# Attention with the values held in 32-column strips of TensorE and a transposed output, in a block of adapter projections, attention and routed experts

## What was changed

The tile of the values gets zeros: for two heads it holds the 16 columns of the first, 16 columns of zeros, and the 16 columns of the second. A head's values are now the stationary operand, 32 columns wide (the 16 of the head and 16 zeros, on the side of its neighbour), and the transposed probabilities stream, 128 columns. Two heads accumulate in one strip of 32 rows of the bank; the four matmuls of a group go to two strips in turn. The result is `o` transposed and not yet normalised; VectorE copies 64 rows of it to `oT` for each group. The row sums come from exp, with `accum_out`. VectorE takes their reciprocals, each repeated 16 times, into a 128 x 256 tile; TensorE transposes that tile where it transposed `o`, and VectorE multiplies it into `oT`. The copy of `oT` on ScalarE is gone. The memset of the ones becomes one of the zeros.

```diff
--- before.py
+++ after.py
@@ -105,12 +105,11 @@
         qT = sb("qT", [128, C, S])
         kT = sb("kT", [128, C, S])
         kM = sb("kM", [128, C, CH, S])
-        vaug = [sb(f"vaug{i}", [S, NH, HD + 1]) for i in range(2)]
+        vpad = [sb(f"vpad{i}", [S, NH // 2, 3, HD]) for i in range(2)]
         P = sb("P", [S, G, GH, S])
         nmax = sb("nmax", [S, G, GH])
         PT = [sb(f"PT{i}", [S, GH, S]) for i in range(2)]
-        rsum = sb("rsum", [S, 2, GH])
-        o = sb("o", [S, NH, HD])
+        rsum = sb("rsum", [S, NH])
         oT = sb("oT", [128, C, S])
         xb = sb("xb", [S, H])
         x1 = [sb(f"x1_{i}", [S, H]) for i in range(2)]
@@ -136,6 +135,7 @@
 
         We = sb("We", [128, E * WE])
         be = sb("be", [128, E * BE])
+        rinv = x2T[:].rearrange("p c t -> p (c t)")
         table = kM[:].rearrange("p c h t -> p (c h t)")[:, 0:TK * 256].rearrange("c (k p two) -> c k p two", k=TK, two=2)
         zrow = xb
         scratch = sb("scratch", [128, 1])
@@ -195,7 +195,7 @@
         s_zeros = sem("zeros_written")
         s_tinit = sem("table_init_stored")
         names = ("xa_ready xa_done h_ready h_done q_ready q_done k_ready k_done v_ready v_done scores_ready "
-                 "km_done mask_done max_done exp_done pt_ready pt_done pv_ready rsum_done norm_done oT_ready oT_done "
+                 "km_done mask_done max_done exp_done pt_ready pt_done pv_ready evac_done rinv_done rinvT_ready oT_done "
                  "x1_ready x1_done x1T_ready x1T_done x2_ready x2_done x2T_ready x2T_done lg_ready lg_done "
                  "xb_done top_done topi_done topf_done onehot_done sel_done rank_ready rank_done prod_done "
                  "slotrow_done dtop_done etop_done esum_done einv_done "
@@ -445,14 +445,6 @@
             keep_busy(11, zeros[:, 0:128], zeros)
             pe.wait_ge(s_first, 32)
 
-            def t_o(b):
-                wait(pe, z["norm_done"], b * G + G)
-                wait(pe, z["lg_done"], b)
-                of = o[:].rearrange("q h d -> q (h d)")
-                for c in range(C):
-                    m = pe.transpose(M[0][:, c * S:(c + 1) * S], of[:, c * 128:(c + 1) * 128], ident[:])
-                m.then_inc(z["oT_ready"], 1)
-
             def t_wo(b):
                 wait(pe, z["oT_done"], b + 1)
                 wait(pe, z["rank_done"], b)
@@ -497,8 +489,8 @@
 
             def p_xa(b, par, half):
                 wait(pe, s_early[par], (half + 1) * 48)
+                wait(pe, z["lg_done"], b - 2)
                 wait(pe, z["oT_done"], b - 1)
-                wait(pe, z["lg_done"], b - 2)
                 for c in range(C):
                     m = pe.matmul(M[0][0:RANK, 0:S], AT[par][:, c, :], xT[par][:, c, :], start=(c == 0), stop=(c == C - 1))
                 m.then_inc(z["xa_ready"], 1)
@@ -538,7 +530,7 @@
 
             def transp(b, g):
                 wait(pe, z["exp_done"], b * G + (g + 1))
-                wait(pe, z["norm_done"], b * G + (g - 1))
+                wait(pe, z["evac_done"], b * G + (g - 1))
                 for n in range(GH):
                     m = pe.transpose(PB[g % 2][:, n * S:(n + 1) * S], P[:, g, n, :], ident[:])
                 m.then_inc(z["pt_ready"], 1)
@@ -546,10 +538,21 @@
             def pv(b, g, par):
                 wait(pe, z["pt_done"], b * G + (g + 1))
                 wait(pe, z["v_done"], b + 1)
-                for n in range(GH):
-                    m = pe.matmul(PB[g % 2][:, n * (HD + 1):(n + 1) * (HD + 1)], PT[g % 2][:, n, :],
-                                  vaug[par][:, g * GH + n, :], start=True, stop=True)
+                first = g * GH % CH
+                for n in (0, 2, 1, 3):
+                    at_row = (first + n) // 2 * 2 * HD
+                    v = vpad[par][:, (g * GH + n) // 2].rearrange("k t d -> k (t d)")[:, n % 2 * HD:(n % 2 + 2) * HD]
+                    m = pe.matmul(PB[g % 2][at_row:at_row + 2 * HD, 0:S], v, PT[g % 2][:, n, :],
+                                  start=(n % 2 == 0), stop=(n % 2 == 1))
                 m.then_inc(z["pv_ready"], 1)
+
+            def t_rinv(b):
+                wait(pe, z["rinv_done"], b + 1)
+                wait(pe, z["lg_done"], b)
+                for c in range(C):
+                    m = pe.transpose(M[0][:, c * S:(c + 1) * S],
+                                     rinv[:, c * 128:(c + 1) * 128], ident[:])
+                m.then_inc(z["rinvT_ready"], 1)
 
             def step(i, par, half):
 
@@ -562,7 +565,7 @@
                 if within(i, -2):
                     t_rank(i - 2)
                 if tail:
-                    t_o(i - 1)
+                    t_rinv(i - 1)
                     linger(i, last=3)
                 if attn:
                     scores(i, 2)
@@ -713,8 +716,10 @@
 
                 if first == 0:
                     wait(act, z["max_done"], b * G + (g + 1))
+                    wait(act, z["rinv_done"], b)
                 for n in range(first, last):
-                    m = act.activation(P[:, g, n, :], P[:, g, n, :], ACT.Exp, bias=nmax[:, g, n:n + 1])
+                    m = act.activation(P[:, g, n, :], P[:, g, n, :], ACT.Exp, bias=nmax[:, g, n:n + 1],
+                                       accum_out=rsum[:, g * GH + n:g * GH + n + 1])
                 if last == GH:
                     m.then_inc(z["exp_done"], 1)
 
@@ -735,8 +740,6 @@
 
             def step(i, par, half):
                 attn, proj, tail = within(i, 0), within(i, 1), within(i, -1)
-                if tail:
-                    evac(two(oT), M[0][:, 0:C * S], "oT_ready", "oT_done", i - 1, "x1_ready", i - 1)
                 if attn:
                     exps(i, 0)
                     exps(i, 1)
@@ -799,12 +802,12 @@
             dve.memset(zeros[:], 0.0).then_inc(s_zeros, 1)
             dve.memset(selsum[:], 0.0).then_inc(z["selsum_done"], 1)
             for i in range(2):
-                last = dve.memset(vaug[i][:, :, HD:HD + 1], 1.0)
+                dve.memset(vpad[i][:, :, 1], 0.0)
             dve.memset(one_e[:], 1.0).then_inc(s_init, 1)
             dve.wait_ge(s_first, 32)
 
             def heads(ap):
-                return ap.rearrange("q (h d) -> q h d", h=NH)
+                return ap.rearrange("q (p e d) -> q p e d", e=2, d=HD)
 
             def masked(b, g):
                 wait(dve, z["scores_ready"], b * G + (g + 1))
@@ -820,15 +823,25 @@
                 masked(b, g)
                 maximum(b, g)
 
-            def norm(b, g):
+            def inverse(b):
+                wait(dve, z["exp_done"], (b + 1) * G)
+                wait(dve, z["rinvT_ready"], b)
+                wait(dve, z["lg_ready"], b)
+                dve.reciprocal(rinv.rearrange("q (h d) -> q h d", d=HD),
+                               rsum[:].unsqueeze(2).broadcast_to([S, NH, HD])).then_inc(z["rinv_done"], 1)
+
+            def evac(b, g):
                 wait(dve, z["pv_ready"], b * G + (g + 1))
-                pvo = PB[g % 2][:, 0:GH * (HD + 1)].rearrange("q (n d) -> q n d", d=HD + 1)
-                dve.reciprocal(rsum[:, g % 2, :], pvo[:, :, HD]).then_inc(z["rsum_done"], 1)
-                wait(dve, z["rsum_done"], b * G + (g + 1))
-                wait(dve, z["oT_ready"], b)
-                dve.tensor_tensor(out=o[:, g * GH:(g + 1) * GH, :], in0=pvo[:, :, 0:HD],
-                                  in1=rsum[:, g % 2, :].unsqueeze(2).broadcast_to([S, GH, HD]), op=ALU.mult)\
-                    .then_inc(z["norm_done"], 1)
+                if g == 0:
+                    wait(dve, z["x1_ready"], b)
+                rows = slice(g % 2 * 4 * HD, (g % 2 + 1) * 4 * HD)
+                dve.tensor_copy(oT[rows, g // 2, :], PB[g % 2][rows, 0:S]).then_inc(z["evac_done"], 1)
+
+            def norm(b):
+                wait(dve, z["evac_done"], (b + 1) * G)
+                wait(dve, z["rinvT_ready"], b + 1)
+                oTf = oT[:].rearrange("p c t -> p (c t)")
+                dve.tensor_tensor(out=oTf, in0=M[0][:, 0:C * S], in1=oTf, op=ALU.mult).then_inc(z["oT_done"], 1)
 
             def x1_out(b, par, half):
                 wait(dve, z["x1_ready"], b + 1)
@@ -854,7 +867,7 @@
             def v_out(b, par):
                 wait(dve, z["v_ready"], b + 1)
                 wait(dve, z["pv_ready"], (b - 1) * G)
-                dve.tensor_tensor(out=vaug[par][:, :, 0:HD], in0=heads(M[1][:, 0:H]), in1=heads(bv[:]), op=ALU.add)\
+                dve.tensor_tensor(out=vpad[par][:, :, 0:3:2], in0=heads(M[1][:, 0:H]), in1=heads(bv[:]), op=ALU.add)\
                     .then_inc(z["v_done"], 1)
 
             def choose(b):
@@ -909,6 +922,9 @@
                 th = half if par else half - 1
                 if within(i, -2):
                     ranked(i - 2)
+                if tail:
+                    evac(i - 1, 3)
+                    norm(i - 1)
                 if attn:
                     softmax(i, 1)
                 if proj:
@@ -925,11 +941,11 @@
                 if within(i, -2):
```

(8 more changed lines are left out.)

## What the kernel has to compute

```python
x = x + attn(cond(x, W, A, Bm, scalings, itok_B_0_6), Wq, bq, Wk, bk, Wv, bv, Wo, bo)
x = x + ffn(cond2(x, itok_B_0_15, W2, b2), ...)      # 16 experts, top 4 of each row

def attn(h, ...):
    q, k, v = (h @ W.T + b).reshape(B, S, 16, 16)     # each with its own W and b
    scores = einsum('bqhd,bkhd->bhqk', q, k) / sqrt(16)
    scores = where(causal, scores, finfo.min)
    p = softmax(scores, axis=-1)
    o = einsum('bhqk,bkhd->bqhd', p, v).reshape(B, S, H)
    return o @ Wo.T + bo
```

## Where the time went without the edit

| what | value |
|---|---|
| median of 3 runs | 595.51 us |
| the profiled execution's own time | 594.68 us |
| its span, first to last instruction | 592.9 us |
| mean granted TensorE clock | 0.967 of full speed |
| TensorE matmuls (PE), busy | 547.2 us (92%) |
| TensorE weight loads (PEld), busy | 378.1 us (64%) |
| VectorE (DVE), busy | 391.6 us (66%) |
| ScalarE (ACT), busy | 244.4 us (41%) |
| GpSimd (POOL), busy | 293.1 us (49%) |
| TensorE busy between 60 and 220 us | 160.0 of 160.0 us |

### Profiler output for the unedited kernel

One profiled execution on the slowest core, in us unless ns is written; L12 is line 12 of the kernel. 1 busy time (PEld: TensorE's weight loads), 2 busy tenths in 40 slices (PEclk: granted clock), 3 DMA queues, 4 the chain that ended last, 5 costly groups with the idle time before them and its releaser, 6 DMA issues.

```text
span 592.9 us, 11606 instructions
## 1 busy us (share of the span) xinstructions
PE 547.2 (92%) x2870; PEld 378.1 (64%) x2871; DVE 391.6 (66%) x1099; ACT 244.4 (41%) x705; POOL 293.1 (49%) x275
## 2 busy tenths in 40 slices
PE   9999999999999999999989999999999999999300
PEld 4777777888777788877435666666666666666200
DVE  0556665555666655567415788888888888888376
ACT  2565555566555555665203333333333333333100
POOL 2321455544445554445435666666666667664200
PEclk9999999999999999999989999999999999999755
DMA  6704765645656444433012222222222222221399
GB/s 203 239 26 129 144 135 87 135 133 114 129 135 144 127 86 134 127 104 129 19 28 71 88 86 91 84 85 88 87 90 83 87 85 90 88 88 58 111 410 370
DMA packets 39319, 70.42 MB, mean 119 GB/s; under 512 B 9906, under 2 KB 25266, under 8 KB 39282
## 3 DMA queue, kind: packets, MB, share of 16 engines
q1 hardware_dynamic: 29666, 49.39, 29.8%
q0 software_dynamic: 9632, 20.79, 11.2%
HBM read 53.18 MB, written 17.24 MB: 119 GB/s over the span
## 4 chain that ended last, share of the span: by engine, by line
PE 89%; DMA 4%; SPq 2%; DVE 2%; issue 1%; ACT 1%; POOL 0%; POOLq 0%; DVEq 0%; ACTq 0%
PE bank L667 23%; PE bank L682 11%; PE bank L550 9%; PE bank L536 9%; PE bank L520 5%; PE bank L543 5%; PE bank L437 3%; PE bank L513 3%; PE bank L675 3%; PE bank L660 3%; PE bank L461 3%; PE bank L475 2%; PE bank L527 2%; PE bank L514 2%; DMA We<-y_rows 2%; SPq L352 2%
## 5 line engine op out<-in xcount | busy, mean ns | idle before, releaser
L667 PE MATMUL bank<-We,PT 128*128 x316 | 148.8, 593 | 0.3 <-ACT PT L777 0.3
L379 POOL TENSOR_TENSOR kM<-kT,small 128x1024 f32<-128x1024 f32 x32 | 60.0, 1896 | 136.1 <-ACT kT L730 136.1
L419 POOL DMA_INDIRECT y_rows<-WqT,WkT x79 | 79.3, 1004 | 62.6 <-DVE WqT L1009 36.7
L717 ACT ACTIVATE P<-P,nmax 128x128 f32<-128x128 f32 x256 | 82.7, 394 | 5.8 <-DVE nmax L817 5.3
L682 PE MATMUL bank<-We,PT 128*128 x316 | 81.5, 380 | 1.5 <-ACT PT L790 1.5
L999 DVE TENSOR_TENSOR P<-bank,be 128x512 f32<-128x512 f32 x79 | 54.6, 691 | 39.8 <-PE bank L667 39.5
L777 ACT ACTIVATE PT<-bank 128x256 f32<-128x256 f32 x79 | 30.3, 384 | 122.2 <-PE bank L660 122.2
L667 PEld LDWEIGHTS bank<-We,PT 128*128 128x128 f32 x316 | 53.9, 190 | 38.3 <-issue 38.3
L388 POOL DMA_INDIRECT slot_table<-pairs,slot_row x64 | 62.1, 971 | 28.3 <-issue 21.8
L550 PEld LDWEIGHTS bank<-vaug,PT 128*128 128x128 f32 x512 | 62.2, 192 | 11.4 <-ACT PT L724 11.3
L536 PE MATMUL bank<-kM,qT 128*128 128x512 f32 x128 | 66.5, 603 | 0.0
(11 more groups left out here) (118 smaller groups left out, 820.6 us busy)
## 6 DMA issues: line engine op xcount, KB each, us to landing
We<-in_experts SPq DMA_DIRECT2D x16, 768.0 KB, 6.5
We<-y_rows SPq DMA_DIRECT2D x8, 1024.0 KB, 11.8
be<-in_expert_biases SPq DMA_DIRECT2D x16, 384.0 KB, 9.2
W<-in_W SPq DMA_DIRECT2D x16, 256.0 KB
xT<-in_xT SPq DMA_DIRECT2D x16, 128.0 KB
xrow<-in_x SPq DMA_DIRECT2D x16, 128.0 KB
b<-in_b SPq DMA_DIRECT2D x16, 128.0 KB
out_rows<-x SPq DMA_DIRECT2D x16, 128.0 KB, 5.3
```

The source lines that it names most:

```text
L379: pool.tensor_tensor(out=kM[:, c], in0=kT[:, c, :].unsqueeze(1).broadcast_to([128, CH, S]), in1=kmask[:].unsqueeze(2).broadcast_to([128, C ...
L419: pool.indirect_dma_start(out=y_rows, out_offset=bass.IndirectOffsetOnAxis(ap=row_of[:, t:t + 1], axis=0), in_=yb[t % 2][:], in_offset=Non ...
L667: m = pe.matmul(GU[par][:], xgT[par][:, c * 128:(c + 1) * 128], We[:, bass.ds(e * WE + c * 2 * D, 2 * D)], start=(c == 0), stop=(c == C - 1))
L717: m = act.activation(P[:, g, n, :], P[:, g, n, :], ACT.Exp, bias=nmax[:, g, n:n + 1])
```

## A guess before measuring

TensorE set the pace at 17.13 us a batch; after the change a loop through VectorE and TensorE, 6.3 plus 11.6, takes 17.9 us, 0.8 more, over about 15 batches 12 us: 607 us, range 585 to 620.

## On the chip

New time over old: 1.0278, so slower.

The changed kernel takes 610.9 us (median of 4 runs, 610.59 to 612.53), the kernel before, on the same chip, 595.44 us (4 runs). The ratio is 1.0278, with a 95% interval of 1.0262 to 1.0295: 15.5 us slower.

A forecast was written before the change was run, and what follows sets the result against it.

The forecast's parts named there:

- loop through both engines: VectorE from logits to AT product, 6.3 us, then back to the logits, 11.6: together 17.9 us a batch, 0.8 over 17.13.
- The length of the reciprocal: VectorE's reciprocal of 256 columns, estimated at 1.5 us from a 4-column one of 180 ns, 4 ns more a column.
- the normalisations that went away: Third and second normalisation on VectorE, between logits and row maximum: 0.4 and 0.1 us taken off the 4.2 us.
- The rank work: VectorE work between row maximum and AT product, claimed to add 0.5 us to the stretch from the logits.
- The last evacuation and the product with the inverses: VectorE work that must end before TensorE overwrites the bank with the AT product: 0.6 us.
- From the AT product to the logits: The rest of the batch: 12.0 us before the change, less 0.4 for two quicker groups, 11.6.
- The saving on TensorE: Probability-value groups of eight records fall from 0.96 to 0.75 us if strips overlap, 0.8 us less a batch.
- What had to come first: VectorE's reciprocal must end before TensorE's new transposes; its estimated size is 1.5 us.
- the old slack: VectorE's gap before the change, from the row maximum's end at 203.14 to the AT product at 204.12, where added work stands.
- The sums of exp: Row sums that exp accumulates lengthen ScalarE's work; counted as hidden, no size given.
- The rival: VectorE's reciprocal at about 1 ns a column, 0.4 us: 0.8 us a batch saved, 583 us; chance of faster 0.27.

## Review

### Why the prediction was right

The forecast was slower, 607 us in a range of 585 to 620, for a loop through both engines that grows from 17.13 to 17.9 us a batch. Measured were 610.9 us and 18.20 us a batch.

**The main cause.** The change takes the reciprocal of the row sums only after it has repeated them to 256 columns, and on VectorE that reciprocal takes 1.73 us. It stands between the logits of one batch and the softmax of the next, where VectorE had 1 us of slack at most (two unused reciprocals of 1.9 us together, put at this place of the kernel before, made a batch 0.84 us longer), and TensorE then waits: 1.02 us more before the transposes of the inverses and 0.71 us more before the product with AT. With the reciprocal taken of the 16 sums and then spread by a copy, all else of the change kept, the kernel took 592.0 us, 0.57% faster than before (interval 0.39 to 0.74%) instead of 2.8% slower. Nearly the whole loss lies in the batches: their work ends at 308.34 us in the changed kernel and at 293.35 before. Of the 1.52 us a batch that the short reciprocal gave back, 1.18 is the reciprocal itself. About 0.38 more is a small bf16 addition of VectorE that took 0.16 instead of 0.54 us. It is quick in the traces wherever GpSimd's own addition does not run beside it, and no run tried this alone. That the kernel came out faster than the one before, and not about level with it, rests on this.

**The length of the reciprocal.** The forecast drew it from a 4-column one of 180 ns, 16 ns over what an ordinary operation of 4 columns should take, and got 1.5 us. It took 1.73 us. This was right in kind, with the term 0.2 us too small. That it came so near was in part luck: a difference of 16 ns over 4 columns was stretched to 256, and a few ns either way would have moved the result by some tenths of a us.

**The loop.** From logits to the AT product on VectorE the forecast had 6.3 us; the trace has 6.49 (208.12 to 214.61). The logits to the end of the row maximum took 5.0 us, forecast 5.2, and two errors cancel in it: the reciprocal added 1.66 us instead of 1.5, and the normalisations that went away gave back 0.8 us instead of 0.5. The rank work took 0.57, forecast 0.5. The last evacuation and the product with the inverses took 0.90 us, forecast 0.6: the copy takes 0.33 us to the start of the product, the product 0.42, and 0.15 us more pass before TensorE starts. From the AT product to the logits it was 18.20 - 6.49 = 11.7 us, forecast 11.6. The sum closes within 0.3 us a batch, and that over some 13 to 15 batches is the 4 us by which the forecast is short.

**The saving on TensorE.** Forecast were 0.2 us a group, 0.8 us a batch. A group takes 0.56 us instead of 0.81 to 0.90, 1.17 us less a batch, but what comes before each group takes about 0.09 us longer, 0.35 us in all, so 0.8 us net. The size was right, in part by luck: the overlap gave more than forecast, and the loss before each group, which the forecast did not have, took the surplus. That loss stands in the kernel with all heads in one strip too, so it does not come from the overlap; its cause stays open. The saving comes from two strips that work at once: with all heads in one strip a group took 0.99 us, longer than with 17 columns streamed. In the changed kernel the balance of the batch from 214.61 to 232.81 us is -1.17 for the groups, +0.35 before them, +1.78 of the two waits (1.04 and 0.74) and +0.11 elsewhere: 1.07 us.

**What had to come first.** The forecast gave as the reason that the inverses must be ready for the transposes. That is where the wait shows, but it isn't needed for a loss: two unused reciprocals of 1.9 us together, put at the same place of the kernel before, cost 15.0 us, with TensorE waiting for the rank and for VectorE's sum behind the output projection instead. So other work of this length at this place of VectorE's queue costs too; the forecast treated the old slack as unused time before one wait, and it is shared by several.

**The sums of exp.** They were counted as hidden. ScalarE got 16 reads of 0.19 us a batch, and without them (and so without the normalisation, all else kept) the kernel took 610.6 us: hidden.

**The rival.** The forecast said that with a reciprocal at 1 ns a column the saving would stand and the time be 583 us. With the reciprocal of 16 sums and a copy, 0.48 us together, it was 592.0 us. A batch then takes 16.68 us, so 0.45 us less than before and not 0.8: the loop did not close inside TensorE's pace. It still sets the batch, 4.98 us from logits to AT product and 11.70 us back to the logits, with TensorE waiting about 0.2 us before the AT product, and would have been 0.38 us longer but for the small addition. So this rival was too hopeful even at its own price of the reciprocal. Of the 6.0 us that the batches gained, 3.6 were left when the expert tiles began, after a longer wait for the table of slots and more time at the lower clock.

### What to carry to other kernels

Take a reciprocal at its narrowest and spread the result: in these traces its time per column was about six times that of a product or a sum, and a broadcast before it multiplies the dear part. When an engine that is busy only two thirds of the time gets new work, find its fully busy stretch between two waits of the leading engine, and add the work there; the share of busy time says nothing of it. Work with 32 output columns should go to different strips (fewer columns, or more than two strips, were not tried), and the rows before and after such groups should be counted too.

### What the runs showed of the hardware

The reciprocal of VectorE took 153 ns for 1 column, 233 for 16, 948 for 128 and 1,734 for 256: 6.1 to 6.4 ns a column beyond 16, where products and sums rise by 1.0 ns a column (224 ns for 64 columns, 416 for 256). The page "VectorE: DVE Perf Modes" of the Trainium skill, section "First, the fixed hardware budget", says that the reciprocal is an iterative division with a repeat count of 8; it gives no time. These four durations show a cost that grows with the columns; they do not test the count.

Two column strips overlap also when two matmuls in a row go to the same strip: 0.56 us a group in either order. One would expect the second pair to wait for the first; how they pass one another was not settled.

A read of the accumulated sum stands in the trace as an instruction of its own on ScalarE, 191 ns, after each exp; it lengthened the step from the start of one exp to that of the next from 0.30 to 0.39 us.

A bf16 addition of 16 columns on VectorE took 0.54 to 0.63 us where GpSimd's float32 addition of 256 columns ran beside it or started before it had ended, and 0.15 to 0.18 us elsewhere, in every batch of the steady pipeline. The traces show that the two go together; no run moved GpSimd's addition alone.
